# Two residual sums moved from VectorE to GpSimd in a three-layer attention kernel

**Trace summary.** How to read it: one execution, slowest core, us unless ns; L and a number is a source line. 1 busy time by engine, 2 the same in 40 slices (tenths; PEclk the granted TensorE clock), 3 DMA queues, 4 the chain that set the end, 5 groups by cost and what they waited for, 6 DMA issues and landing times.

```text
span 1756.7 us, 33530 instructions
## 1 busy us (share of the span) xinstructions
PE 1526.2 (87%) x9864; PEld 953.3 (54%) x9864; DVE 1144.7 (65%) x3309; ACT 1210.1 (69%) x2387; POOL 137.6 (8%) x129
## 2 busy tenths in 40 slices
PE   1667898979899898989989898998979899898986
PEld 0343655646474664647466464645656564655654
DVE  3736576675767767575776757667765766777564
ACT  2133777676777777677777767777786777778677
POOL 0001010100001010000101000010101001010100
PEclk9889998999999898999989899999989999898999
DMA  5003122230402223040222304032230403123030
GB/s 121 22 0 73 38 65 82 49 96 18 126 1 67 78 49 96 18 127 0 67 78 49 96 18 127 0 75 70 49 96 19 126 0 84 61 49 96 19 90 13
DMA packets 62684, 105.63 MB, mean 60 GB/s; under 512 B 14630, under 2 KB 32934, under 8 KB 62662
## 3 DMA queue, kind: packets, MB, share of 16 engines
q1 hardware_dynamic: 62662, 105.36, 23.3%
HBM read 45.49 MB, written 8.39 MB: 31 GB/s over the span
## 4 chain that ended last, share of the span: by engine, by line
PE 69%; ACT 12%; issue 9%; DVE 6%; SPq 1%; DMA 1%; ACTq 0%; DVEq 0%; POOL 0%; POOLq 0%
PE heads_a L1210 12%; PE ring_b L1293 12%; PE heads_a L1242 7%; PE ring_a L1172 7%; PE heads_b L1315 7%; PE ring_b L1263 6%; PE ring_b L1285 5%; PE ring_a L1126 3%; ACT logits L641 3%; PE ring_b L1172 3%; PE ring_a L1144 2%; ACT turned L654 2%; PE ring_a L1188 2%; ACT probs_a L543 2%; PE ring_b L1270 2%
## 5 line engine op out<-in xcount | busy, mean ns | idle before, releaser
L641 ACT ACTIVATE logits<-logits,row_max 128x512 f32<-128x512 f32 x512 | 366.7, 718 | 185.3 <-DVE row_max L979 183.8
L979 DVE CUSTOM_DVE_ANT_0 logits<-ring_b,log_adj 128x512 f32<-128x512 f32 x512 | 345.2, 687 | 182.2 <-issue 181.1
L1293 PE MATMUL ring_b<-ident,logits 128*128 128x128 f32 x2048 | 338.6, 292 | 68.8 <-ACT logits L641 61.8
L901 DVE SCALAR_TENSOR_TENSOR probs_a<-ring_a,fc_cols,exp_adj_t 128x512 f32<-128x512 f32 x544 | 372.0, 744 | 27.8 <-PE ring_a L1188 27.8
L1293 PEld LDWEIGHTS ring_b<-ident,logits 128*128 128x128 f32 x2048 | 254.5, 148 | 215.7 <-issue 142.0
L654 ACT ACTIVATE turned<-ring_b 128x512 f32<-128x512 f32 x512 | 294.6, 590 | 80.0 <-PE ring_b L1293 76.9
L1285 PE MATMUL ring_b<-k_stack,q_stack 100*128 100x512 f32 x512 | 257.6, 509 | 31.8 <-DVE v L965 24.3
L1210 PE MATMUL heads_a<-probs_a,v 128*32 128x512 f32 x1088 | 263.1, 600 | 22.2 <-ACT heads L588 14.1
L1210 PE MATMUL heads_a<-probs_a,fc_cols 128*32 128x512 f32 x1088 | 263.0, 600 | 0.0
L1210 PEld LDWEIGHTS heads_a<-probs_a,v 128*32 128x32 f32 x1088 | 57.8, 109 | 140.2 <-issue 86.7
L1242 PE MATMUL heads_a<-v,probs_a 128*128 128x258 f32 x512 | 125.7, 388 | 3.4 <-DVE x L959 2.3
(11 more groups left out here) (106 smaller groups left out, 2121.8 us busy)
## 6 DMA issues: line engine op xcount, KB each, us to landing
adj_rows<-in_adj_dram SPq DMA_DIRECT2D x17, 1024.0 KB, 5.6
log_adj<-in_adj_dram SPq DMA_DIRECT2D x32, 512.0 KB, 3.5
q_stack<-q_hi SPq DMA_DIRECT2D x128, 128.0 KB, 2.3
k_stack<-k_hi SPq DMA_DIRECT2D x128, 128.0 KB, 2.4
x_rows<-in_x_dram SPq DMA_DIRECT2D x17, 512.0 KB, 3.5
q_stack<-q_lo SPq DMA_DIRECT2D x64, 128.0 KB, 2.4
k_stack<-k_lo SPq DMA_DIRECT2D x64, 128.0 KB, 2.4
out_dram<-qk_f SPq DMA_DIRECT2D x16, 512.0 KB, 3.4
```

The lines of the kernel that those rows point to most:

```text
L641: nc.scalar.activation(tile, tile, ACT.Exp, bias=row_max[:, it, h:h + 1], scale=-1.0, accum_out=row_sum[:, it, h:h + 1]).then_inc(probs_b_ ...
L901: nc.vector.scalar_tensor_tensor(probs_a[:, (p + 1) % 2, k, jt, :], bank_a(ring, ("g", h)), fc_cols[:, 0, jt, 32 + h:33 + h], exp_adj_t[:, ...
L979: nc.vector.tensor_tensor_reduce(logits[:, u % LOG_BUFS, :], bank_b(ring, ("score", u)), log_adj[:, it, :], -1.0, FAR, ALU.add, ALU.min, r ...
L1293: mm = nc.tensor.transpose(bank_b(ring, ("turned", u))[:, jt * P:(jt + 1) * P], logits[:, u % LOG_BUFS, jt * P:(jt + 1) * P], ident[:])
```

**Old kernel.**

| | before |
|---|---|
| median of 3 runs | 1759.35 us (1757.83 to 1766.43) |
| profiled execution, its own time | 1759.17 us |
| its span | 1756.7 us |
| TensorE busy (matmul) | 1526.2 us, 87% |
| VectorE busy | 1144.7 us, 65% |
| ScalarE busy | 1210.1 us, 69% |
| GpSimd busy | 137.6 us, 8% |
| chain that ended last | PE 69%, ACT 12%, issue 9%, DVE 6% |
| mean granted TensorE clock | 0.94 |

**Task.**

```python
attn_in = layer_norm(x, g1, b1)
attn = graph_attention(attn_in, adj, W1, a_src1, a_dst1) + x        # residual of layer 1
attn_in2 = layer_norm(attn, g2, b2)
x3 = graph_attention(attn_in2, adj, W2, a_src2, a_dst2) + attn      # residual of layer 2

Q, K, V = x3 @ W_q + b_q, x3 @ W_k + b_k, x3 @ W_v + b_v            # 8 heads of 32
scores = Q K^T / sqrt(32) + a[:, None] + c[None, :] + log(adj + 1e-9)
out = softmax(scores) @ V + x3                                      # residual of the outputs
```

**Change tried.** The two sums `x2 += x_rows` (two halves a graph) and `out_rows += x3_kept` (two halves a graph) are taken from VectorE's program and put into GpSimd's. GpSimd does each as soon as VectorE has written that half. VectorE's second layer norm now waits for `x2_ready` ahead of the first tile of each half; the order of everything else stays.

```diff
 # GpSimd
+            def first_layer_residual(b):
+                for n in range(2):
+                    A.wait_emptied(pool, b, ("back", 2 * n + 1))
+                    rows = slice(2 * n, 2 * n + 2)
+                    pool.tensor_tensor(x2[:, rows, :], x2[:, rows, :], x_rows[:, rows, :],
+                                       ALU.add).then_inc(x2_ready, 1)
+
+            def attention_residual(ring, b):
+                pool.wait_ge(x3_ready, b.count(1, 1))
+                for n in range(2):
+                    ring.wait_emptied(pool, ring.batch(b), ("back", n))
+                    rows = slice(2 * n, 2 * n + 2)
+                    pool.tensor_tensor(out_rows[:, rows, :], out_rows[:, rows, :], x3_kept[:, rows, :],
+                                       ALU.add).then_inc(out_ready, 1)
+
             def first(a, n):
                 inverse_deviation(a, 0)
+                first_layer_residual(a)
                 inverse_deviation(a, 1)
                 inverse_deviation(n, 0)
                 low_parts(B0, a, a)
 
             def pair(n, a, b):
+                first_layer_residual(a)
                 inverse_deviation(a, 1)
                 inverse_deviation(n, 0)
                 low_parts(Bb, b, a)
+                attention_residual(Bb, b)
 
             def last(b):
-                pass
+                attention_residual(BL, b)
 # VectorE
                 for it in range(IT):
+                    if layer == 1 and it % 2 == 0:
+                        dve.wait_ge(x2_ready, b.count(IT // 2, it // 2 + 1))
                     ins = nc.vector.bn_stats(stats[:, it, :], rows[:, it, :])
...
-                    A.wait_emptied(dve, b, ("back", tiles[-1]))
-                    rows = slice(2 * n, 2 * n + 2)
-                    nc.vector.tensor_tensor(x2[:, rows, :], x2[:, rows, :], x_rows[:, rows, :],
-                                            ALU.add).then_inc(x2_ready, 1)
-                if 1 in halves:
-                    dve.wait_ge(x2_ready, b.count(IT // 2, IT // 2))
...
                 for n in range(2):
-                    rows = slice(2 * n, 2 * n + 2)
                     normalised_rows(ring, b, n)
-                    ring.wait_emptied(dve, ring.batch(b), ("back", n))
-                    nc.vector.tensor_tensor(out_rows[:, rows, :], out_rows[:, rows, :], x3_kept[:, rows, :],
-                                            ALU.add).then_inc(out_ready, 1)
```

**Predicted.** The prediction took the chain of waits at each round's turn to run through VectorE's rows: fifteen rounds at 1.84 us give 27.6 us, less 0.6 at the end and some 2 for handing over, 25 us: 1734 us, range 1717 to 1749 us.

**After the run.** The edit cost 3.4% of the run time.

The changed kernel took 1820.07 us (median of 4 runs, 1816.43 to 1820.43) where the kernel before took 1759.22 us: the ratio is 1.0338, with a 95% interval of 1.0321 to 1.0355. It is slower by 61 us.

A forecast was written before the change was run, and what follows sets the result against it.

The forecast's parts named there:

- The step that failed: At the round's turn on VectorE: what stood behind the first two sums needs only TensorE's data, nearly there; 0.61 us each.
- The part behind it: At the round's turn: three VectorE sums ahead of the first unit of biased attention hold 1.84 us together.
- about 1.7 (25 / 15): Gain over fifteen rounds: 27.6 us, less 0.6 at the end and some 2 for handing over, gives 25 us.
- GpSimd's sums: The sums moved to GpSimd: 1.28 us for this shape, as its subtraction of 128x512 shows.
- the sum of layer 1's second half: On GpSimd: still nearly done when VectorE, after one more unit and two tiles of statistics, asks for it.
- handing a half over: Second layer norm, in the slower case: a hand-over of about 0.1 us each round, beside GpSimd's 0.6 us slower sum.
- storing the outputs later: Outputs stored some 0.7 us later, next adjacency load too; costs little, since its readers come about 6 us after.
- the slower sums: At the kernel's very end nothing hides the slower sums: about 0.6 us, once.
- The strongest way to the other side: Layer 1's second half sets the round through the second layer norm: 1770 us; chance of slower overall 0.05.

**Why the prediction was wrong.**

The main cause of the 61 us is not in the sums. The change made VectorE's program two instructions shorter ahead of its loop, and with that the loop was fetched again at each of the 14 jumps back (70 of the 71 additional packets), and VectorE stood 6.4 us ahead of the round's first reciprocal (89.4 us in all). With two memsets put ahead of the loop, and all else of the change kept, the kernel took 1719.40 us in place of 1820.07: the place of the loop costs 101 us, 7.2 us for each jump, and the two sums on GpSimd gain 41 us against the kernel before (1760.83 us beside it). Without the refetch the time would have been inside the stated range of 1717 to 1749 us, at its lower end.

- The step that failed: the prediction said that what follows the two products of the outputs "needs only data from TensorE, which were nearly there", and so let VectorE go on at once. The data were there; the instructions were not. Between the second product and the reciprocal lies the jump back of VectorE's loop, and the reciprocal came 6.01 us later. No row of before could show it: in the kernel before no instruction packet goes over q14 between 300 and 1600 us.
- The part behind it, that VectorE's sums at the round's turn hold the first unit, was right and was sized too small. From the first product of the outputs to ScalarE's first exponential it took 5.11 us before (983.30 to 988.41) and 2.97 us with the two memsets (964.77 to 967.74): 2.14 us, where 1.84 were forecast. Over 15 rounds the kernel gained 2.76 us each (41.4 / 15), where the forecast had about 1.7 (25 / 15). The line of before from which this is counted:

```profile
983.30 0.69 DVE L907 TENSOR_TENSOR qk_f<-ring_b,recip_b 128x512 f32<-128x512 f32 x1 [4.60 <-PE ring_b L1221]
```

- What makes up the other 0.6 us of a round was not isolated. TensorE's rows moved with it: with the two memsets the transposes of the probabilities took 326.8 us in place of 338.6, the scores 247.3 in place of 257.6, the values of the biased attention 69.8 in place of 80.9, and the mean granted clock was 0.960 in place of 0.940. In the 31 us from the round's turn the granted clock was 0.83 (964 to 995 us) in place of 0.78 (983 to 1014 us). The shorter pause at the turn may have brought this part of the clock back; that was not tested.
- GpSimd's sums took 1.27 us, as forecast (1.28). The forecast let the sum of layer 1's second half be nearly done when the statistics ask for it, and it was: with the two memsets the four statistics took 1.60 us, where they took 1.40 before, so VectorE waited 0.2 us in each round (0.8 for the first graph). The forecast took 0.1 us for handing a half over: there VectorE's product ended at 969.93 us and GpSimd's sum began at 970.00, 0.07 us. In the changed kernel without the memsets the wait is gone from the third graph on. The four statistics in the two kernels, with the memsets and before:

```profile
970.46 1.60 DVE L856 BATCH_NORM_STATS2 stats<-x 128x6 f32<-128x256 f32 x4
```

```profile
992.13 1.40 DVE L832 BATCH_NORM_STATS2 stats<-x 128x6 f32<-128x256 f32 x4
```

- That the engines slowed each other does not show: with the two memsets, the unit at 967.01 us ran beside GpSimd's sums in 0.69 us, and the same unit took 0.69 us before (987.68), with GpSimd idle.
- The forecast said that storing the outputs later, and loading the next adjacency later with it, costs little, as the readers come about 6 us after. With the two memsets VectorE did come to wait for that load, in 14 of the 15 rounds and once ahead of the loop (first line: us in total, times, longest); before, it waited only ahead of the loop (second line). What this cost the kernel was not isolated.

```profile
DVE neg_adj_max L883 <- DMA adj_rows<-in_adj_dram: 31.4, 15, 5.5
```

```profile
DVE neg_adj_max L859 <- DMA adj_rows<-in_adj_dram: 3.7, 1, 3.7
```

- At the very end the slower sums cost 0.56 us: from the first product to the store's issue 3.34 us with the sums on GpSimd and the two memsets, 2.78 us before. The forecast had 0.6.
- The strongest way to the other side was given as GpSimd's sum setting the round through the second layer norm, 1770 us. The time did end on that side, at 1820, but by another way, and that one was not thought of.

Where the loop is fetched again, its place also sets how long VectorE stands. The kernel before, sums on VectorE and all, took 1813.65 us with 96 memsets ahead of the loop (2.6 us idle at each turn) and 1881.49 us with 126 (8.3 us); the changed kernel took 1775.51 us with 96 (3.1 us) and 1718.74 us with 130 (none). With 126, as in the change, the loop begins one or two instructions ahead of a block's end, if a block begins where the kernel before begins its loop (an estimate from the two waits), and VectorE needs the next block almost at once. The traces agree: in the changed kernel VectorE's sequencer waited 3.6 us for the loop's first instruction and 3.2 us more ahead of the reciprocal, and with 126 memsets 3.17 and 5.62 us; with 96, where some 30 instructions stand in the first block, it waited 3.10 us for the first instruction and then went on. Of the changed kernel's five packets in a round two fell into the idle stretch and three behind it.

The runs show when the loop was fetched again and how many packets came. They do not show how much of a program VectorE holds. By the estimate of the blocks, the loop stayed in the three kernels where it lies over three blocks (11, 12 and 13 packets) and was fetched again in the four where it lies over four (82 and 83 packets); why the fourth block makes the difference was not shown.

**What to carry to other kernels.**

A change that adds or removes instructions in VectorE's program can move its loop against the packets in which the program is fetched (8192 bytes each here), and that alone moved this kernel by 101 us in one direction while the change proper gained 41. The runs show it for VectorE; the other engines were not tried. After such an edit look first for "issue" ahead of the first instruction of a loop body, once for each jump back, and at the count of instruction packets beside that of the kernel before. If both are there, put a few cheap instructions ahead of the loop, at a place where the engine waits anyway, and measure again before judging the change.

**What the runs showed of the hardware that was not expected.**

- A VectorE loop of 314 instructions was fetched once in the run or anew in each round (12 or 82 packets on q14), according to two instructions ahead of it; a longer one of 322 instructions stayed (11 packets). The length alone doesn't tell.
- In the four kernels that had it, the fetch cost VectorE between 2.6 and 8.3 us at each jump back. With 96 memsets ahead of the loop VectorE stood once (2.6 and 3.1 us); in the changed kernel as it was, and in the kernel before with 126 memsets, it stood twice (6.4 and 8.3 us). By the estimate of the blocks, the loop's first block holds some 30 of its instructions in the first two and one or two in the others.
- The whole kernel lost more than VectorE stood: 7.2 us for 6.4 us at each jump in the changed kernel, 3.8 us for 2.6 us in the kernel before with 96 memsets ahead. In the profiled executions of these two kernels the mean granted clock of TensorE was 0.935 and 0.921, where the same kernels without the fetches had 0.960 and 0.940; how much of the rest that is was not measured by itself.
